# The FFN's down product turned round in a two-layer fusion kernel, with the third norm's transposes moved

## The chip, the cores and the metric

The kernel runs as one program on one core of one Trainium2 chip. The metric is the device time of one execution in microseconds (us); the figure quoted is the median of several. The core has five engines with a queue each: TensorE (PE, matmuls and transposes), VectorE (DVE), ScalarE (ACT), GpSimd (POOL) and SyncE (SP, which here only starts DMAs). They meet through semaphores.

## What is computed

32 samples of 36 image patches and 128 text tokens, 164 tokens of width 192, go through two transformer layers. All arithmetic that counts here is float32.

```python
h = concat(tok(x), txt)                               # (32, 164, 192)
h = h + attn0(norm(h))                                # 6 heads of 32
hid = gelu(norm(h) @ in_weight.T + in_bias)           # 768 wide
h = h + hid @ out_weight                              # the down product
h = h + attn1(norm(h))                                # causal, 12 heads of 16; query, key and value with bias
h = h + moe(norm(h))                                  # 8 experts, top 2, 8 groups of 656 tokens
```

The change concerns `hid @ out_weight` of layer 0 (768 to 192) and the start of layer 1's attention.

## The kernel before

The program has two blocks. The first is a loop over the 32 samples, the second the mixture of experts, which the change does not touch.

**The sample loop.** `batch_loop` (L549) runs a body 35 times, for i from 0 to 34; i from 4 to 29 is a loop of the machine, the others are written out. The body is a software pipeline: `runs(i, lag)` says whether sample i - lag is in range, and one body handles layer 0's attention of sample i (lag 0), the FFN of sample i - 1 (lag 1), layer 1's scores and softmax of sample i - 2 (lag 2), the rest of layer 1's attention and the router of sample i - 3 (lag 3), and the first norm, query, key and value of sample i + 1 (lag -1). The order of the work on every engine is written out by hand, one `body` for each engine: GpSimd L661, TensorE L772, VectorE L1141, ScalarE L1305. A sample's 164 tokens are two tiles of 82 partitions; the transposed activations (`x1T` to `x4T`) are two spans of 128 features, the second overlapping the first by 64.

**PSUM banks.** `USES` (L71 to L76) lists every use of a PSUM bank in one iteration, in the order of TensorE's queue: name, lag, bank. Before TensorE writes a bank, `free(name)` (L775) waits for the semaphore `taken` of the use of the same bank that came before. Before TensorE reads what another engine copied out, `have(pe, name, at)` (L360) waits for the same semaphore of that name. `full` says that TensorE is done with a bank. Each `wait` in the loop compares with a value in a register.

**TensorE's body in order** (lag in brackets): `scores0(0)` (0); `probs1(0)`, `probs1(1)` (3), transposes of layer 1's probabilities; query and key of layer 1 (2), L905 to L913, with `whole` (L729) and `rest` (L736); `probs1(2)`, `probs1(3)`; `scores0(1)`; `probs1(4)`, `probs1(5)` (L844); transposes x2T (1) and x1T (-1) (L721); `weigh1` (3, L870 and L875); `probs0(0)`, `probs0(1)` (0, L831); `scores1_early` (2, L806, L809); `probs0(2)`, `probs0(3)`; up product of the FFN (1, L729 and L736 with 128 weight columns); `proj1` (3, L883); `scores1_late(0)` (2, L818, L822); `weigh0` (0, L856); **the down product** (1, L960 to L968); `proj0` (0, L883); x4T's transposes (3, L721); `scores1_late(1)` (2); query, key, value of sample i + 1 and value of layer 1 (L729 to L748); **x3T's transposes** (1, L1002 to L1004); router logits (3, L1010).

**VectorE's body** around the change: `top0(0)` (L1070, maxima of the scores), copy of `probs1T_1` (L1109), norm of x1 (L1055), query and key of layer 1 with bias (L1166, L1172), copy of `probs1T_3`, `top0(1)`, copy of `probs1T_5`, `invert0(0)` (L1088, reciprocal of the softmax sums) and `over_sum0(0)` (L1098). GpSimd's `over_sum0(1)` (L652) waits for the same reciprocal, and `probs0(1)` waits for it. Later: copy of att0 (L1214), reciprocal of layer 1 (L1093), addition of the FFN result to `h` (L1062), its norm sums, addition of proj0's result (L1062), its sums, `top1(2)` (L1083), the third and second norm (L1055), k0 with its shift (L1132), value of layer 1 (L1240), copy of x3T (L1247), reciprocal, copy of the logits (L1256).

**ScalarE's body**: exponentials of the scores with their sums (`exps0` L1291, `exps1` L1301), copies out of PSUM (`take`, L1275), Gelu (L1334). After the Gelu: `exps1(1)`, copy of x4T, `exps1(2)`, q0 (L1345), v0.

**SyncE** waits for `taken["ffn"]` of the last sample (L629) before it loads the first expert's weights.

The down product, as it was:

```python
for t in range(2):
    for m in range(FM):                                       # FM = 6
        op = mm(b[0:HT, t * D:(t + 1) * D], hid[:, m, t * HT:(t + 1) * HT],
                ffn_out_s[:, m, :], start=(m == 0), stop=(m == FM - 1))
```

`mm(out, lhsT, rhs)`: the second operand is loaded as weights, the third streams. So 82 tokens stand and the 192 output features run, and the result has the tokens on the partitions. A float32 matmul shows as two records in the trace.

Of the kernel before, what the change touches and what calls it, by code (L numbers as in the profile page):

```python
# [23 lines left out]
T = NPATCH + NTXT  # L24
HT = T // 2
# [40 lines left out]
C_ROW = C_HALF + 8  # L66
# [4 lines left out]
USES = ([("scores0_0", 0, 0), ("probs1T_0", 3, 3), ("probs1T_1", 3, 4), ("q1", 2, 5), ("k1", 2, 6), ("probs1T_2", 3, 3), ("probs1T_3", 3, 4)]  # L71
# [19 lines left out]
def program(nc, patchesT, txt, tok_w, tok_bias, tok_b, wq, wk, wv, wo, anchor_w, anchors, lam,  # L91
# [22 lines left out]
    ones = con[:, C_ONES:C_ONES + 128]  # L114
    mask_bf = sb("mask_bf", [HT, 4 * HT], BF16)
# [72 lines left out]
    hid = cut(128, FM, T)  # L188
    batch_end = cur[0]
# [381 lines left out]
    with nc.Block() as blk:  # L571
# [131 lines left out]
        def _(pe):  # L703
# [68 lines left out]
            def body(i):  # L772
# [132 lines left out]
                if runs(i, 2):  # L905
                    wait(pe, taken["x3T"], at(-1))
                    q_bank, k_bank = free("q1"), free("k1")
                    whole(q_bank, w_attn_s, 0, x3T, 0, 2)
                    whole(k_bank, w_attn_s, D, x3T, 1, 2)
                    for m in range(2):  # L910
                        rest(q_bank, w_attn_s, 0, x3T, 0, 2, m)
                        k_op = rest(k_bank, w_attn_s, D, x3T, 1, 2, m)
                    k_op.then_inc(full["k1"], 1)  # L913
                if runs(i, 3):
                    probs1(2)
                    probs1(3)
# [43 lines left out]
                if runs(i, 1):  # L960
                    b = free("ffn")
                    have(pe, "hid_a", at)
                    have(pe, "hid_b", at)
                    for t in range(2):
                        for m in range(FM):
                            op = mm(b[0:HT, t * D:(t + 1) * D], hid[:, m, t * HT:(t + 1) * HT],  # L966
                                    ffn_out_s[:, m, :], start=(m == 0), stop=(m == FM - 1))
                    op.then_inc(full["ffn"], 1)  # L968
                if runs(i, 0):
                    have(pe, "att0", at)  # L970
                    project("proj0", att0, wo_s)
                if runs(i, 3):
                    wait(pe, x_made[3], at(-2))
                    turn("x4T", x4, free("x4T"))
# [27 lines left out]
                if runs(i, 1):  # L1002
                    wait(pe, x_made[2], at(0))
                    turn("x3T", x3, free("x3T"))  # L1004
# [13 lines left out]
        def _(dve):  # L1018
# [122 lines left out]
            def body(i):  # L1141
# [17 lines left out]
                if runs(i, 3):  # L1159
                    take_probs("probs1T_1", p1T_unit(1), probs_bank("probs1T_1"), at)  # L1160
                if runs(i, -1):
                    norm_apply(0, i + 1, at(2))
                if runs(i, 2):
# [11 lines left out]
                if runs(i, 3):  # L1175
                    take_probs("probs1T_3", p1T_unit(3), probs_bank("probs1T_3"), at)
# [68 lines left out]
                if runs(i, 1):  # L1245
                    need(dve, "x3T", at)
                    V.tensor_copy(x3T.rearrange("p c t -> p (c t)"), bank_of("x3T")[:, 0:2 * T]).then_inc(taken["x3T"], 1)  # L1247
# [21 lines left out]
        def _(act):  # L1269
# [35 lines left out]
            def body(i):  # L1305
# [31 lines left out]
                if runs(i, 2):  # L1337
                    exps1(1, at)
                if runs(i, 3):
                    take("x4T", x4T.rearrange("p c t -> p (c t)"), bank_of("x4T")[:, 0:2 * T], at)  # L1340
# [301 lines left out]
def constants():  # L1642
# [15 lines left out]
    c[:, C_ROW:C_ROW + GT] = (GT * (G - 1) + np.arange(GT))[None, :] * HT + p[:, None]  # L1658
    return c
# [64 lines left out]
```

## Time and profile before

| | us |
|---|---|
| median of 3 runs | 1655.9 (1653.82 to 1656.1) |
| the profiled execution | 1645.35 |
| its span, first to last instruction | 1643.6 |
| PE busy | 1540.4 (94% of the span) |
| DVE busy | 868.8 (53%) |
| ACT busy | 870.8 (53%) |
| POOL busy | 775.2 (47%) |

The mean granted TensorE clock is 0.96 of full speed. The sample loop takes the span up to some 1081 us, the mixture of experts the rest. Every time in the rows further down is in us from the span's start. In a row of a timeline stand the start, the time from the first instruction's start to the last one's end, the engine, the line, the operation, what it writes and reads, the shapes and the number of instructions. Matmuls overlap: a following row starts before the end of the one ahead, so the cost of a group is the distance from its start to the next group's start.

### The profile page before, as it was taken

To read this page: it belongs to the slowest core of one execution; us is meant where nothing else is said; L and a number is where in the kernel's file an instruction comes from. 1 tells how busy PE (TensorE), PEld (TensorE's weight loads), DVE (VectorE), ACT (ScalarE), POOL (GpSimd) and SP (SyncE) were. 2 spreads that over 40 slices of the span, in tenths; PEclk is the share of its full clock that TensorE was granted. 3 is DMA by queue.
4 is the path that set the end of the run, shared out by engine and by line. 5 is a ranking of instruction groups with operands and counts; after the bars stand their busy time and mean duration, and the time that the engine had idled before them with its cause. 6 is when DMAs were issued, how large, how long until landed. Compare 5 with 4: busy or idle time off the path is not lost. (4 is left out here: it accounts for less than half of the span.)

```text
span 1643.6 us, 39931 instructions
## 1 busy us (share of the span) xinstructions
PE 1540.4 (94%) x14640; PEld 1344.9 (82%) x14640; DVE 868.8 (53%) x2546; ACT 870.8 (53%) x3307; POOL 775.2 (47%) x692
## 2 busy tenths in 40 slices
PE   6799999999999999999999997769879999999994
PEld 6678888888888888888888886658879999999994
DVE  2477777777777777877877767543131120220100
ACT  1367677677677677776776773412222232333231
POOL 0234344343434434444343432606687777876365
PEclk9789999999999999999999997679989999999997
DMA  9994000000000000000000000264233333333322
GB/s 254 182 229 141 1 0 0 0 0 0 0 0 0 0 0 0 0 0 0 0 0 0 0 2 1 58 193 125 65 81 69 93 79 75 88 78 82 81 54 29
DMA packets 102296, 84.67 MB, mean 52 GB/s; under 512 B 33775, under 2 KB 96197, under 8 KB 102244
## 3 DMA queue, kind: packets, MB, share of 16 engines
q1 hardware_dynamic: 62668, 58.34, 14.3%
q0 software_dynamic: 33024, 16.67, 5.4%
q10 hardware_dynamic: 6552, 8.95, 1.7%
q8 instruction: 34, 0.56, 0.1%
q14 instruction: 18, 0.15, 0.0%
HBM read 39.92 MB, written 42.95 MB: 50 GB/s over the span
## 5 line engine op out<-in xcount | busy, mean ns | idle before, releaser
L1301 ACT ACTIVATE arena<-bank,arena 82x82 f32<-82x82 f32 (+1 forms) x768 | 263.7, 359 | 117.2 <-DVE arena L1083 117.2
L657 POOL TENSOR_TENSOR arena<-arena 82x492 f32<-82x492 f32 x180 | 178.4, 1004 | 241.2 <-DVE arena L1093 241.2
L1507 PE MATMUL bank<-arena 128*104 128x192 f32 x1536 | 265.2, 330 | 0.0
L1507 PEld LDWEIGHTS bank<-arena 128*104 128x104 f32 x1536 | 245.4, 170 | 15.8 <-issue 15.8
L1275 ACT ACTIVATE arena<-bank 82x492 f32<-82x492 f32 (+1 forms) x318 | 151.0, 525 | 178.3 <-PE bank L844 107.3
L1487 PE MATMUL bank<-arena 128*128 128x208 f32 (+1 forms) x1536 | 232.1, 351 | 0.0
L1487 PEld LDWEIGHTS bank<-arena 128*128 128x128 f32 (+1 forms) x1536 | 201.0, 191 | 16.3 <-issue 16.1
L644 POOL TENSOR_TENSOR arena<-arena,con 82x2 f32<-82x2 f32 x128 | 89.1, 696 | 255.2 <-DVE arena L1049 255.2
L544 POOL DMA_INDIRECT slots_in<-arena,to_slot_g x128 | 181.1, 1414 | 51.0 <-issue 50.0
L1425 POOL DMA_INDIRECT arena<-slots_out,from_slot_g x112 | 164.4, 1468 | 40.7 <-issue 38.9
L652 POOL TENSOR_TENSOR arena<-arena 82x492 f32<-82x492 f32 x64 | 92.6, 1463 | 156.3 <-DVE arena L1088 156.3
L1551 DVE SCALAR_TENSOR_TENSOR arena<-arena,h 82x192 f32<-82x192 f32 x56 | 19.8, 411 | 265.8 <-DMA arena<-slots_out,from_slot_g 265.8
L1301 ACT ACTIVATION_READ_ACCUMULATOR arena<-bank,arena 82x1 f32 x768 | 155.8, 203 | 0.0
L1588 ACT ACTIVATE arena<-bank 128x416 f32<-128x416 f32 (+1 forms) x256 | 89.5, 437 | 123.8 <-PE bank L1487 123.8
L729 PE MATMUL bank<-arena 128*96 128x164 f32 (+1 forms) x896 | 154.4, 314 | 0.0
L1291 ACT ACTIVATE arena<-bank,arena 82x164 f32<-82x164 f32 x384 | 144.6, 392 | 8.2 <-DVE arena L1070 8.2
L1083 DVE TENSOR_REDUCE arena<-bank 82x2 f32<-82x328 f32 (+1 forms) x288 | 125.0, 486 | 44.4 <-PE bank L809 41.2
L966 PE MATMUL bank<-arena 128*82 128x192 f32 x768 | 131.2, 328 | 3.3 <-ACT arena L1334 3.0
L729 PEld LDWEIGHTS bank<-arena 128*96 128x96 f32 (+1 forms) x896 | 131.6, 181 | 1.2 <-issue 0.5
L966 PEld LDWEIGHTS bank<-arena 128*82 128x82 f32 x768 | 114.1, 152 | 20.1 <-issue 9.2
L1606 ACT ACTIVATE arena<-bank 104x384 f32<-104x384 f32 x56 | 27.5, 490 | 171.7 <-PE bank L1507 171.7
L844 PE MATMUL bank<-con,arena 82*82 82x82 f32 x1152 | 106.9, 244 | 7.5 <-DVE arena L1109 7.2
(127 smaller groups left out, 2569.1 us busy)
## 6 DMA issues: line engine op xcount, KB each, us to landing
slots_in<-arena SPq DMA_DIRECT2D x1, 10088.0 KB, 62.6
arena<-slots_in SPq DMA_DIRECT2D x64, 157.6 KB
slots_out<-arena SPq DMA_DIRECT2D x1, 9984.0 KB, 88.7
slots_out<-arena ACTq DMA_DIRECT2D x56, 156.0 KB
arena<-in_wi SPq DMA_DIRECT2D x16, 384.0 KB, 6.1
arena<-in_wo_moe SPq DMA_DIRECT2D x8, 576.0 KB, 8.1
out<-arena SPq DMA_DIRECT2D x14, 240.0 KB
arena<-in_patchesT SPq DMA_DIRECT2D x2, 1296.0 KB, 10.5
```

Source lines behind the costliest of these rows:

```text
L544: nc.gpsimd.indirect_dma_start(out=slots_in, out_offset=bass.IndirectOffsetOnAxis(ap=to_slot_g[:, n:n + 1], axis=0), in_=xg[:, n % GT, :], ...
L657: op = P.tensor_tensor(rows, rows, inv, ALU.mult)
L729: mm(b[0:wide, m * T:(m + 1) * T], w[:, 1 - half, col + m * wide:col + (m + 1) * wide], xT[:, 1 - half, :], start=(m == 0), stop=False)
L844: op = tr(b[0:HT, j * HT:(j + 1) * HT], src, ident[0:HT, 0:HT])
L966: op = mm(b[0:HT, t * D:(t + 1) * D], hid[:, m, t * HT:(t + 1) * HT], ffn_out_s[:, m, :], start=(m == 0), stop=(m == FM - 1))
L1083: V.tensor_reduce(o, s, AX.X, ALU.max, negate=True).then_inc(nmax1_made[g], 1)
L1275: A(dst, src, ACT.Copy).then_inc(taken[name], 1)
L1291: op = A(p0[:, t, hd, :], bank[r][0:HT, m * T:(m + 1) * T], ACT.Exp, bias=nmax0[:, t, hd:hd + 1], accum_out=sum0[:, t, hd:hd + 1])
L1301: op = A(dst[:, hd, :], bank[r][0:HT, n * w:(n + 1) * w], ACT.Exp, bias=nmax1[:, t, hd:hd + 1], accum_out=sum1[:, t, hd:hd + 1])
L1425: P.indirect_dma_start(out=yg[:, n, :], out_offset=None, in_=slots_out, in_offset=bass.IndirectOffsetOnAxis(ap=from_slot_g[:, n:n + 1], ax ...
L1487: return mm(hid_banks[b][:, k * SLOTS:(k + 1) * SLOTS], wi_s[e][rows, c, m * 128:(m + 1) * 128], xinT[e % 2][rows, c, :], start=start, sto ...
L1507: op = mm(y_banks[e % 2][0:CT, t * D:(t + 1) * D], hidT[e % 2][:, m, t * CT:(t + 1) * CT], wo_moe_s[e][:, m, :], start=(m == 0), stop=(m = ...
```

## The change

The down product is turned: the FFN's output weights stand and the 164 tokens run. The first 128 output features take 6 matmuls with 128 weight columns. The other 64 features take 6 matmuls with 64 weight columns, three of them summed on partitions 0 to 63 and three on 64 to 127, in two column halves of the array. The second half of the hidden activations is waited for only at the fourth of the 6. The result stands transposed in PSUM (`ffnT`, bank 6); ScalarE copies it to a new SBUF tile `ffT` after `exps1(1)` and ahead of x4T's copy; after `proj0` TensorE brings it back into token order in bank 4 (`ffn`): for each token tile a transpose of the first 128 features and a matmul with `stacked`, a constant of two identities of 64 on top of each other, which also adds the two partial sums. VectorE's addition reads `ffn` from bank 4.

x3T's transposes leave the end of TensorE's body and stand in the next one, after `probs1(1)`, in bank 7 instead of 4, followed by `probs1(2)` and `probs1(3)`; query and key of layer 1 come after these. VectorE's copy of x3T moves with them, to a place after the copy of `probs1T_1`, and its copy of `probs1T_3` moves ahead of query and key. The router's logits go to bank 4 instead of 6. The constants grow by 64 columns.

```diff
-USES = (... ("probs1T_1", 3, 4), ("q1", 2, 5), ("k1", 2, 6), ("probs1T_2", 3, 3), ("probs1T_3", 3, 4)]
+USES = (... ("probs1T_1", 3, 4), ("x3T", 2, 7), ("probs1T_2", 3, 3), ("probs1T_3", 3, 4), ("q1", 2, 5), ("k1", 2, 6)]
...
-        + [("scores1_1", 2, 0), ("att0", 0, 5), ("ffn", 1, 6), ("proj0", 0, 7), ("x4T", 3, 5)]
-        + [("scores1_2", 2, 0), ... ("v1", 2, 3), ("x3T", 1, 4), ("logits", 3, 6)])
+        + [("scores1_1", 2, 0), ("att0", 0, 5), ("ffnT", 1, 6), ("proj0", 0, 7), ("ffn", 1, 4), ("x4T", 3, 5)]
+        + [("scores1_2", 2, 0), ... ("v1", 2, 3), ("logits", 3, 4)])
...
+    stacked = con[:, C_STACK:C_STACK + 64]
+    ffT = cut(128, 2 * T)
...
# TensorE
                 if runs(i, 2):
-                    wait(pe, taken["x3T"], at(-1))
+                    wait(pe, x_made[2], at(-1))
+                    turn("x3T", x3, free("x3T"))
+                if runs(i, 3):
+                    probs1(2)
+                    probs1(3)
+                if runs(i, 2):
+                    have(pe, "x3T", at)
                     q_bank, k_bank = free("q1"), free("k1")
...
-                if runs(i, 3):
-                    probs1(2)
-                    probs1(3)
...
                 if runs(i, 1):
-                    b = free("ffn")
+                    b = free("ffnT")
                     have(pe, "hid_a", at)
-                    have(pe, "hid_b", at)
-                    for t in range(2):
-                        for m in range(FM):
-                            op = mm(b[0:HT, t * D:(t + 1) * D], hid[:, m, t * HT:(t + 1) * HT],
-                                    ffn_out_s[:, m, :], start=(m == 0), stop=(m == FM - 1))
-                    op.then_inc(full["ffn"], 1)
+                    for m in range(FM):
+                        if m == 3:
+                            have(pe, "hid_b", at)
+                        mm(b[:, 0:T], ffn_out_s[:, m, 0:128], hid[:, m, :], start=(m == 0), stop=False)
+                    for m in range(3):
+                        for half in range(2):
+                            op = mm(b[64 * half:64 * half + 64, T:2 * T], ffn_out_s[:, m + 3 * half, 128:D],
+                                    hid[:, m + 3 * half, :], start=False, stop=(m == 2))
+                    op.then_inc(full["ffnT"], 1)
                 if runs(i, 0):
                     have(pe, "att0", at)
                     project("proj0", att0, wo_s)
+                if runs(i, 1):
+                    have(pe, "ffnT", at)
+                    b = free("ffn")
+                    for t in range(2):
+                        tr(b[0:HT, t * D:t * D + 128], ffT[:, t * HT:(t + 1) * HT], ident)
+                        op = mm(b[0:HT, t * D + 128:(t + 1) * D], ffT[:, T + t * HT:T + (t + 1) * HT], stacked,
+                                start=True, stop=True)
+                    op.then_inc(full["ffn"], 1)
...
-                if runs(i, 1):
-                    wait(pe, x_made[2], at(0))
-                    turn("x3T", x3, free("x3T"))
...
# VectorE
                     take_probs("probs1T_1", p1T_unit(1), probs_bank("probs1T_1"), at)
+                if runs(i, 2):
+                    need(dve, "x3T", at)
+                    V.tensor_copy(x3T ..., bank_of("x3T")[:, 0:2 * T]).then_inc(taken["x3T"], 1)
                 if runs(i, -1):
                     norm_apply(0, i + 1, at(2))
+                if runs(i, 3):
+                    take_probs("probs1T_3", p1T_unit(3), probs_bank("probs1T_3"), at)
                 if runs(i, 2):
                     need(dve, "q1", at)
...
-                if runs(i, 3):
-                    take_probs("probs1T_3", p1T_unit(3), probs_bank("probs1T_3"), at)
...
-                if runs(i, 1):
-                    need(dve, "x3T", at)
-                    V.tensor_copy(x3T ..., bank_of("x3T")[:, 0:2 * T]).then_inc(taken["x3T"], 1)
...
# ScalarE
                     exps1(1, at)
+                if runs(i, 1):
+                    take("ffnT", ffT, bank_of("ffnT")[:, 0:2 * T], at)
                 if runs(i, 3):
                     take("x4T", x4T ..., bank_of("x4T")[:, 0:2 * T], at)
...
+    c[p, C_STACK + p % 64] = 1.0
```

## Rows read from the trace of the kernel before

**Rows 1.** Windows: busy time of each engine, granted clock, DMA share, GB/s
```profile
core 0: us, PE busy (x) PEld busy (x) DVE busy (x) ACT busy (x) POOL busy (x), PEclk, DMA share, GB/s
240.00:900.00 660.00, 656.89 (x7602) 557.94 (x7599) 500.66 (x1431) 483.85 (x1981) 268.40 (x281) 1.00 0.00 0
1006.00:1013.00 7.00, 5.59 (x38) 4.55 (x41) 4.45 (x12) 1.02 (x2) 1.64 (x1) 0.50 0.01 2
1300.00:1637.00 337.00, 320.77 (x2122) 298.40 (x2120) 42.40 (x146) 98.41 (x251) 225.71 (x164) 0.99 0.32 72
```

**Rows 2.** Timeline of TensorE, first half of one iteration (start, us, engine line)
```profile
601.19 0.80 PE L794 MATMUL bank<-arena 32*82 32x164 f32 x12
...
602.80 1.29 PE L729 MATMUL bank<-arena 128*96 128x164 f32 x8
...
604.75 1.05 PE L844 MATMUL bank<-con,arena 82*82 82x82 f32 x12
605.73 0.80 PE L794 MATMUL bank<-arena 32*82 32x164 f32 x12
...
609.88 1.20 PE L831 MATMUL bank<-con,arena 82*82 82x82 f32 x12
```

**Rows 3.** Timeline of VectorE, first half of the same iteration
```profile
603.24 0.66 DVE L1109 COPY arena<-bank 82x492 f32<-82x492 f32 x1
...
604.87 1.02 DVE L1166 SCALAR_TENSOR_TENSOR arena<-bank,con,arena 96x328 f32<-96x328 f32 x2 [0.24 <-PE bank L736]
...
606.22 0.66 DVE L1109 COPY arena<-bank 82x492 f32<-82x492 f32 x1
606.80 1.30 DVE L1070 TENSOR_REDUCE arena<-bank 82x2 f32<-82x328 f32 x3
...
608.59 0.17 DVE L1088 RECIPROCAL arena<-arena 82x6 f32<-82x6 f32 x1
```

**Rows 4.** Timeline of GpSimd, 608.0 to 610.2 us
```profile
608.85 1.49 POOL L652 TENSOR_TENSOR arena<-arena 82x492 f32<-82x492 f32 x1 [4.62 <-DVE arena L1088]
```

**Rows 5.** Timeline of TensorE from 610.506 us: the second group of L831
```profile
610.48 0.60 PE L831 MATMUL bank<-con,arena 82*82 82x82 f32 x6
```

**Rows 6.** Timeline of TensorE, the down product and the iteration's end
```profile
618.42 1.31 PE L856 MATMUL bank<-arena 82*32 82x164 f32 x24
619.75 4.10 PE L966 MATMUL bank<-arena 128*82 128x192 f32 x24
623.68 1.47 PE L883 MATMUL bank<-arena 96*82 96x192 f32 x8
624.99 0.45 PE L721 MATMUL bank<-con,arena 82*128 82x82 f32 x4
...
630.24 0.50 PE L721 MATMUL bank<-con,arena 82*128 82x82 f32 x4
630.88 0.72 PE L1010 MATMUL bank<-arena 128*82 128x8 f32 x8
631.58 0.66 PE L794 MATMUL bank<-arena 32*82 32x164 f32 x9
```

**Rows 7.** Timeline of ScalarE, 623.4 to 627 us
```profile
623.57 0.21 ACT L1301 ACTIVATION_READ_ACCUMULATOR arena<-bank,arena 82x1 f32 x1
625.47 0.44 ACT L1275 ACTIVATE arena<-bank 128x328 f32<-128x328 f32 x1 [1.70 <-PE bank L721]
```

**Rows 8.** Timeline of VectorE, second half of the same iteration
```profile
622.11 0.48 DVE L1214 COPY arena<-bank 96x328 f32<-96x328 f32 x1
...
624.00 0.56 DVE L1062 TENSOR_TENSOR h<-bank,h 82x384 f32 x1
...
630.27 0.48 DVE L1132 TENSOR_TENSOR arena<-bank,arena 96x328 f32<-96x328 f32 x1
```

**Rows 9.** Timeline of TensorE, the FFN's up product of the same iteration
```profile
613.06 1.87 PE L729 MATMUL bank<-arena 128*128 128x164 f32 x12
614.86 1.10 PE L736 MATMUL bank<-arena 64*128 64x164 f32 x12
```

**Rows 10.** Timeline of TensorE in iteration 32, 994 to 1011 us
```profile
1006.60 2.96 PE L844 MATMUL bank<-con,arena 82*82 82x82 f32 x18 [6.90 <-DVE arena L1109]
```

More of the change, by code:

```diff
@@ L65 @@
 C_HALF = C_BASE + 128
-C_ROW = C_HALF + 8
+C_STACK = C_HALF + 8
+C_ROW = C_STACK + 64
 C_ALL = C_ROW + 8
-USES = ([("scores0_0", 0, 0), ("probs1T_0", 3, 3), ("probs1T_1", 3, 4), ("q1", 2, 5), ("k1", 2, 6), ("probs1T_2", 3, 3), ("probs1T_3", 3, 4)]
+USES = ([("scores0_0", 0, 0), ("probs1T_0", 3, 3), ("probs1T_1", 3, 4), ("x3T", 2, 7), ("probs1T_2", 3, 3), ("probs1T_3", 3, 4), ("q1", 2, 5), ("k1", 2, 6)]
         + [("scores0_1", 0, 0), ("probs1T_4", 3, 3), ("probs1T_5", 3, 4), ("x2T", 1, 7), ("x1T", -1, 6), ("att1", 3, 5),
@@ L1160, in body @@
                     take_probs("probs1T_1", p1T_unit(1), probs_bank("probs1T_1"), at)
+                if runs(i, 2):
+                    need(dve, "x3T", at)
+                    V.tensor_copy(x3T.rearrange("p c t -> p (c t)"), bank_of("x3T")[:, 0:2 * T]).then_inc(taken["x3T"], 1)
                 if runs(i, -1):
                     norm_apply(0, i + 1, at(2))
+                if runs(i, 3):
+                    take_probs("probs1T_3", p1T_unit(3), probs_bank("probs1T_3"), at)
                 if runs(i, 2):
@@ L1244, in body @@
                         v_bias_s.rearrange(mine, two=2, d=HD1), ALU.add).then_inc(taken["v1"], 1)
-                if runs(i, 1):
-                    need(dve, "x3T", at)
-                    V.tensor_copy(x3T.rearrange("p c t -> p (c t)"), bank_of("x3T")[:, 0:2 * T]).then_inc(taken["x3T"], 1)
                 if runs(i, 2):
```

2 rows, old and new, of the table USES are left out of this document.

## The prediction

> **What bounds the kernel now.** I read the windows first. In the middle of the batch loop TensorE is busy 656.89 of 660 us at a granted clock of 1.00 [rows 1], so the loop costs what TensorE's queue costs. Next I read the timeline of one iteration, engine by engine, at 601 to 632 us. The next iteration's first scores start at 631.58 after 601.19: 30.39 us an iteration [rows 2, 6]. From here S is 601.19, the start of the iteration.
>
> A full TensorE does not mean that nobody is close behind. Two places show it. At 610.48 TensorE starts the second group of layer 0's probability transposes, 0.14 us after GpSimd finishes their input at 608.85 + 1.49 = 610.34 [rows 4, 5]. Its first group began at 609.88 and half of the 0.98 us that 12 such records take (604.75 to 605.73) would have it ready at 610.37 [rows 2]. So TensorE already waits 0.1 us there. The wait ends a chain: query and key are out of TensorE (604.75), VectorE takes them at 604.87, works on to the reciprocal that ends at 608.59 + 0.17 = 608.76, and GpSimd starts at 608.85 [rows 2 to 4]. The second place is the end: VectorE finishes k0 at 630.27 + 0.48 = 630.75 [rows 8], 0.8 us before the next scores start. These two are what the change must not touch, and it touches both.
>
> **The product turned.** Removed: 24 records of 192 columns, 619.75 to 623.68, 3.93 us [rows 6]. Added, first, 12 records with 128 weight columns and 164 tokens: the rows hold the same shape, 613.06 to the next start at 614.86, 1.80 us [rows 9]. Then 12 records with 64 weight columns, in two column halves. Not in the trace; bounds: 24 records in three column groups take 1.31 us, so 12 take 0.66 [rows 6]; one at a time they take 1.80 like the full ones [rows 9]. I take two at a time, half of 1.80: 0.90. Then the way back, four transpose records with 128 moving columns: between 0.16 each (3.93/24, 192 columns) and 0.08 (0.98/12, 82 columns), 0.11 each; and four with 64 moving columns, like the router's (8 records from 630.88 to 631.58): 0.09 each [rows 2, 6]. Together 0.8. Sum 3.5 against 3.93: TensorE alone wins 0.43 us an iteration, 14 us in 32.
>
> **Its wait.** The way back needs ScalarE's copy of the partial result, and that copy stands behind the second-last exponentials. ScalarE's last instruction of these starts at 623.57 and frees the engine about 0.1 later; the copy has the shape of x4T's, 0.44 [rows 7]; with 0.14 until TensorE sees it, 624.3. The product itself would be done at 619.75 + 2.7 = 622.45. The cover is proj0, 1.31 us (623.68 to 624.99) [rows 6], but proj0 needs att0, which VectorE copies at 622.11 for 0.48 [rows 8]: it runs from 622.73 to 624.04. So the way back starts at 624.3, not earlier, ends at 625.1, and x4T's transposes come 0.1 us later than before (624.99) instead of 0.4 to 0.7 earlier. The gain is gone.
>
> **What is late next.** VectorE's addition of the FFN result moves from 624.00 to the last record's end, 624.3 + 0.7 + 0.2 = 625.2. Behind it VectorE has work without a gap: the addition's norm sums, the second addition and its sums, three maxima, four norm instructions, then k0 at 630.27, 6.27 us from the first addition's start, and its 0.48 [rows 8]. k0 is now taken at 625.2 + 6.75 + 0.14 = 632.1. The next scores wait for it; they started at 631.58. ScalarE's q0 hangs on the same maxima and comes at the same time. Second half: +0.5 us, although TensorE, without x3T's transposes, would be ready at about 631.0.
>
> **The moved steps.** x3T's transposes, 0.64 us (630.24 to 630.88), leave the end of the iteration [rows 6] and stand before layer 1's query and key, with probs1(2) and probs1(3) between. Before, query and key began at S + 1.61 (602.80). Now: transposes to S + 2.25; probs1(2) to 2.74; probs1(3) waits for VectorE's copy of probs1T_1, 603.24 + 0.66 = S + 2.71, and 0.14, so it runs from 2.85 to 3.34 [rows 2, 3]. Meanwhile VectorE, whose copies follow each other by 0.58 (606.22 to 606.80), does x3T's copy from S + 2.63. It has 328 columns like att0's, 0.48 [rows 3, 8], and is seen at 3.25: just in time. Query and key run from 3.3 to 5.3; they ended at 3.56 (604.75). VectorE takes them 1.7 us later. It has one copy less in front of the maxima, since probs1T_3's 0.58 (606.22 to 606.80) moved ahead [rows 3]. Left: 1.1 us later at the division, at GpSimd, and at TensorE's 610.48, which was already waiting for exactly this. First half: +1.1 us, of which 0.64 is the moved work and 0.5 idle.
>
> Queues passed: on VectorE x3T's copy now stands ahead of x1's norm, whose transposes stand behind query and key, scores0(1) and two transpose groups: nothing. On ScalarE the new copy delays x4T's by under 0.5 us, and the logits are last anyway. The x3T copy leaves VectorE's tail, after k0, where nothing waited for it. The logits' new bank waits for the FFN addition, some 5 us back, and probs1T_1 in turn for the logits' copy, three short instructions behind k0, while scores0(0) and probs1(0) run: I cost it at nothing, and at up to 0.2 us if those are slow. No DMA moves; the constants are 64 columns wider, in a load of under 1 MB ahead of the loop: nothing.
>
> **Sum.** 1.1 + 0.5 = 1.6 us for each of the 28 iterations in which all layers run (3 to 30): 45 us. Iterations 2 and 31 nearly so: 3. In iteration 32 TensorE sits 6.90 us behind VectorE's routing [rows 10]; query and key used to run ahead of that wait, 2 to 3.6 us of work, and now come behind it: +3. The rest of the tail is bound by ScalarE and VectorE: 0. Total +52 on the profiled 1645.35 us. The runs' median is 10.5 us higher; nothing says that the difference falls into the parts changed, so I add to the median: 1708.
>
> The bounds: 0.3 us an iteration either way, 9 us, for some ten waits that I place to a tenth or less, and 4 us either way for the tail. The narrow records: at 0.66 nothing changes, since the copy waits for ScalarE; singly, at 1.80, the product is done at 623.4, proj0 at 624.7, +0.4 us, 12 us in all.
>
> **Rivals.** (a) Only the late half holds: the query and key detour is absorbed, because VectorE starts its maxima earlier than I place them. Then 0.64 + 0.5: +35, 1691. The 0.14 us at 610.48 speaks against it. Chance 0.05. (b) The narrow records run singly: 1720. 0.05. (c) Faster: the back transposes never wait. Then TensorE's own sum decides, 0.43 x 32, 1642. The point from which it decides: ScalarE's copy done by 623.6, so that VectorE's chain has k0 ready by 631.1; but its exponentials run to 623.7 [rows 7]. 0.04. Beside it stands a rule of the Trainium skill, TensorEngine Tiling (Array Packing), Key Properties: changing the tiling mode drains the array. Each iteration gets one more change to column halves and one back; by that rule this case would lose part or all of its gain, 1642 to 1656. The step from the three-group records (618.42 + 1.31) to the full ones at 619.75 shows no more than 0.02 us for it [rows 6]. (d) Neither VectorE chain binds: x3T's 0.64 only changes its place, and the way back alone waits for ScalarE, +0.1 us an iteration: 1655.9 + 3 = 1659, same. 0.03. (e) The new idle time, under 2.5 us of 32 in pieces up to 1.1 us, costs TensorE its clock: at 1006 to 1013 us the granted clock was 0.50, 1.2 GHz, after an idle 6.90 us, and 18 transpose records from 1006.60 took 2.96 us, 0.16 each, instead of 0.08 [rows 1, 10]. Were it so in a tenth of the loop's 850 us, whose work would then take twice as long: +85, 1793. Against it: at 1300 to 1637 us TensorE is busy only 320.77 of 337 and keeps 0.99, nearly 2.4 GHz throughout [rows 1]. 0.03. The Trainium skill, TensorE: Matmul & The Clock Gate, A second HAM failure mode, tells of short idles between matmul groups that make the clock swing; by it this case would weigh more, and the row just named does not show it.
>
> **Numbers.** My forecast has 0.80. Alone it spans 1695 to 1721; the range goes out to (a) and a little over (b), 1690 to 1725, and leaves out (c) to (e), 0.10, and what little of the forecast lies beyond. Slower by over 0.2%: 0.80 + 0.05 + 0.05 + 0.03 = 0.93; same 0.03; faster 0.04. 0.2% is about what a measurement of this kernel can tell from no change.
>
> **What would show it.** Iterations of 32.0 us instead of 30.4. VectorE at q1 5.4 us after the first scores instead of 3.7. TensorE idle before the second probs0 group on GpSimd, before proj0 on att0, before the way back on ScalarE's copy, and about 1 us before the next scores on k0. Wrong if the turned product's last record comes over 3 us after its first, if the copy of its result starts before 623.5 of this iteration, or if VectorE shows gaps between the FFN addition and k0.

## The result, and the profile after

The changed kernel takes 1713.86 us, the median of 4 runs (1712.38 to 1726.81), against 1656.0 for the kernel before in the same job (1653.82 to 1657.78). The ratio is 1.0365, with a 95% interval of 1.0321 to 1.041. The profiled execution took 1712.41 us with a span of 1710.6; mean granted clock 0.946, before 0.960.

**Where the time came.** From the start of iteration 3 to that of iteration 31 the loop takes 906.8 us (117.77 to 1024.55), before 850.0 (115.44 to 965.40): +56.8. Ahead of it lie +2.3, behind it +7.9. That makes the +67.0 between the two spans (1710.6 and 1643.6).

The windows come first: the iteration from 571.5, then three pieces of the next one, then the middle of the loop. Columns as in [rows 1].

```profile
571.50:603.30 31.80, 30.13 (x355) 24.93 (x356) 23.08 (x67) 22.66 (x93) 12.40 (x13) 1.00 0.00 0
603.30:605.30 2.00, 2.00 (x28) 1.71 (x28) 1.56 (x6) 0.74 (x3) 1.60 (x2) 0.95 0.00 0
605.30:608.50 3.20, 3.20 (x20) 3.18 (x19) 2.35 (x6) 2.69 (x13) 1.19 (x2) 0.50 0.00 0
608.50:636.30 27.80, 26.27 (x311) 21.58 (x309) 19.24 (x56) 19.22 (x78) 9.61 (x10) 1.00 0.00 0
240.00:900.00 660.00, 626.11 (x7207) 522.71 (x7205) 473.09 (x1351) 460.05 (x1869) 253.44 (x267) 0.97 0.00 0
```

TensorE is busy 626.1 of 660 us where it was busy 656.9 [rows 1]: it now waits. And the clock is 0.97, which it was nowhere in the middle of the loop before. The first iteration runs at 1.00 throughout and takes 31.8 us. The second has 3.2 us at 0.50, which is 1.2 GHz, and takes 33.0. So it goes on: 31.82, 33.03, 31.82, 33.03. I read the two effects apart, the undisturbed iteration first. Its timeline on TensorE, as far as the change reaches, up to the next iteration's first scores and what follows them:

```profile
571.49 0.80 PE L797 MATMUL bank<-arena 32*82 32x164 f32 x12 [1.29 <-DVE arena L1146]
...
573.10 0.45 PE L724 MATMUL bank<-con,arena 82*128 82x82 f32 x4
573.51 1.36 PE L847 MATMUL bank<-con,arena 82*82 82x82 f32 x12
574.70 1.30 PE L732 MATMUL bank<-arena 128*96 128x164 f32 x8
575.93 0.80 PE L739 MATMUL bank<-arena 64*96 64x164 f32 x8
576.66 0.80 PE L797 MATMUL bank<-arena 32*82 32x164 f32 x12
...
580.15 0.76 PE L873 MATMUL bank<-arena 82*32 82x164 f32 x12 [0.16 <-DVE arena L1123]
...
582.34 0.82 PE L809 MATMUL bank<-arena 32*82 32x82 f32 x24
...
591.00 1.95 PE L972 MATMUL bank<-arena 128*128 128x164 f32 x12
592.88 1.06 PE L975 MATMUL bank<-arena 128*64 128x164 f32 x12
593.98 1.53 PE L886 MATMUL bank<-arena 96*82 96x192 f32 x8
595.49 0.31 PE L985 MATMUL bank<-con,arena 128*82 128x128 f32 x1
595.63 0.29 PE L986 MATMUL bank<-con,arena 128*82 128x64 f32 x2
595.76 0.27 PE L985 MATMUL bank<-con,arena 128*82 128x128 f32 x1
595.87 0.29 PE L986 MATMUL bank<-con,arena 128*82 128x64 f32 x2
596.00 0.45 PE L724 MATMUL bank<-con,arena 82*128 82x82 f32 x4
...
601.25 0.75 PE L1024 MATMUL bank<-arena 128*82 128x8 f32 x8
603.30 0.80 PE L797 MATMUL bank<-arena 32*82 32x164 f32 x12 [1.30 <-DVE arena L1146]
...
605.32 1.86 PE L847 MATMUL bank<-con,arena 82*82 82x82 f32 x12
606.98 2.06 PE L732 MATMUL bank<-arena 128*96 128x164 f32 x8
608.96 0.80 PE L739 MATMUL bank<-arena 64*96 64x164 f32 x8
```

S is now 571.49. Layer 1's scores (L809) are the seam between the halves: they start at S + 10.85, before at 611.01, S + 9.82. So the first half lost 1.03 us. From there to the next first scores it is 20.96, before 20.57 (611.01 to 631.58): the second half lost 0.39. The product takes 2.98 (591.00 to 593.98) and the way back 0.51 (595.49 to 596.00), 3.49 together for 3.93 [rows 6]. Of this 0.44 TensorE keeps 0.24: from the product's start to x4T's transposes it is 5.00 (591.00 to 596.00), before 5.24 (619.75 to 624.99 [rows 6]), since proj0 takes 1.51 to the next start and not 1.31. Behind it TensorE waits for ScalarE's copy of the result, which ends at 595.43:

```profile
594.99 0.44 ACT L1289 ACTIVATE arena<-bank 128x328 f32<-128x328 f32 x1
```

The 0.24 shows up as part of the 1.30 us of idle time ahead of the next scores, whose releaser is L1146, VectorE's k0. VectorE's timeline says why k0 is late:

```profile
576.78 1.02 DVE L1185 SCALAR_TENSOR_TENSOR arena<-bank,con,arena 96x328 f32<-96x328 f32 x2 [1.03 <-PE bank L739]
...
578.13 1.30 DVE L1084 TENSOR_REDUCE arena<-bank 82x2 f32<-82x328 f32 x3
579.35 0.66 DVE L1123 COPY arena<-bank 82x492 f32<-82x492 f32 x1
579.92 0.17 DVE L1102 RECIPROCAL arena<-arena 82x6 f32<-82x6 f32 x1
...
596.32 0.55 DVE L1076 TENSOR_TENSOR h<-bank,h 82x384 f32 x1 [1.00 <-PE bank L986]
...
598.10 0.55 DVE L1076 TENSOR_TENSOR h<-bank,h 82x384 f32 x1
...
599.83 1.30 DVE L1097 TENSOR_REDUCE arena<-bank 82x2 f32<-82x328 f32 x3
601.05 1.60 DVE L1069 TENSOR_SCALAR arena<-h,arena 82x192 f32 x4
602.58 0.48 DVE L1146 TENSOR_TENSOR arena<-bank,arena 96x328 f32<-96x328 f32 x1
```

Two chains. The first: VectorE idles 1.03 us for q1, takes it at S + 5.29 (before S + 3.68 [rows 3]), and is 1.03 us late from there on: its copy of `probs1T_5` starts at S + 7.86 and its reciprocal at S + 8.43 (before S + 6.83 and S + 7.40). TensorE meets this at weigh1's second part, which needs the copy: it starts 0.62 after the records ahead of it (579.53 to 580.15), before 0.29, as two rows of the kernel before show:

```profile
608.64 0.46 PE L875 MATMUL bank<-arena 82*32 82x82 f32 x12
608.93 0.74 PE L870 MATMUL bank<-arena 82*32 82x164 f32 x12
```

So of the first half's 1.03 us 0.59 is moved work (the first part of weigh1 starts at S + 7.45, before 608.05, S + 6.86), 0.33 stands at this wait, and the last 0.1 at the probability transposes behind it. The second chain: VectorE idles 1.00 us for the way back (L986), adds the FFN result at 596.32, and then has 6.26 us of work in one piece before k0 at 602.58. TensorE is through with the logits at 602.00 (601.25 + 0.75) and stands until 603.30.

The clock's price is in the last rows of TensorE: the twelve transposes at 605.32 take 1.66 to the next start and the eight full-height records of query and key 1.98, in the undisturbed iteration 1.19 and 1.23. Together 1.22; the iterations differ by 33.03 - 31.82 = 1.21.

### The profile page after: what moved, and what is told of

Its sections match the earlier page's. It is cut to its first block and busy times, and to the rows that moved or that the text cites. A ratio compares the mean times of both kernels' runs of the same rounds, so it can differ in the third digit from the quotient of the medians.

```text
span 1710.6 us, 40379 instructions
## 1 busy us (share of the span) xinstructions
PE 1555.2 (91%) x14832; PEld 1343.8 (79%) x14832; DVE 869.0 (51%) x2546; ACT 885.2 (52%) x3339; POOL 774.7 (45%) x692
## 5 line engine op out<-in xcount | busy, mean ns | idle before, releaser
L1289 ACT ACTIVATE arena<-bank 82x492 f32<-82x492 f32 (+3 forms) x350 | 167.6, 513 | 185.0 <-PE bank L847 133.6
L732 PE MATMUL bank<-arena 128*96 128x164 f32 (+1 forms) x896 | 165.0, 329 | 2.4 <-DVE arena L1177 1.4
L732 PEld LDWEIGHTS bank<-arena 128*96 128x96 f32 (+1 forms) x896 | 142.5, 193 | 3.6 <-DVE arena L1177 1.6
L847 PE MATMUL bank<-con,arena 82*82 82x82 f32 x1152 | 120.7, 260 | 15.7 <-DVE arena L1123 8.6
L847 PEld LDWEIGHTS bank<-con,arena 82*82 82x82 f32 x1152 | 98.2, 134 | 36.3 <-issue 14.1
L1123 DVE COPY arena<-bank 82x492 f32<-82x492 f32 x160 | 103.0, 659 | 10.2 <-PE bank L847 9.1
```

The lines of the kernel that those rows point to most:

```text
L732: mm(b[0:wide, m * T:(m + 1) * T], w[:, 1 - half, col + m * wide:col + (m + 1) * wide], xT[:, 1 - half, :], start=(m == 0), stop=False)
L847: op = tr(b[0:HT, j * HT:(j + 1) * HT], src, ident[0:HT, 0:HT])
L1123: V.tensor_copy(dst, src).then_inc(taken[name], 1)
L1289: A(dst, src, ACT.Copy).then_inc(taken[name], 1)
```

## The experiments

Ten more kernels were run, those of one job on the same chip. "Iteration" is the distance from one iteration's first scores to the next one's, in the middle of the loop. A "fall" is a stretch at half the clock, of about 3.4 us in the kernel after, seen as the pair of rows above.

| kernel | median, us | kernel before, us | ratio (95%) | iteration, us | falls, iterations 3 to 30 |
|---|---|---|---|---|---|
| after | 1713.86 | 1656.0 | 1.0365 (1.0321 to 1.041) | 31.82 | 14, +1.2 each |
| e1_moves_only | 1672.84 | 1652.9 | 1.013 (1.0102 to 1.0158) | 30.85 | 0 |
| e2_turn_only | 1697.04 | 1652.9 | 1.0264 (1.0237 to 1.0291) | 31.38 | 10, +1.6 each |
| e3_filled | 1703.21 | 1652.9 | 1.0303 (1.0277 to 1.0329) | 31.82 | 1 |
| e4_vector_tail | 1659.04 | 1652.9 | 1.0038 (1.0024 to 1.0052) | 30.46 | 0 |
| e5_all_early | 1649.72 | 1649.04 | 1.0002 (0.999 to 1.0015) | 30.17 | 0 |
| e6_straight_again | 1668.83 | 1649.04 | 1.0123 (1.0109 to 1.0138) | 30.78 | 0 |
| e7_half_filled | 1713.7 | 1649.04 | 1.04 (1.0385 to 1.0415) | 31.82 | in every second from 7 on |
| e8_early_copies | 1715.1 | 1649.04 | 1.0398 (1.0383 to 1.0414) | 31.53 | 15, up to +2.8 |
| e9_key_on_scalar | 1633.04 | 1653.05 | 0.989 (0.9865 to 0.9915) | 29.77 | 0 |
| e10_filled_less | 1703.87 | 1653.05 | 1.0308 (1.0267 to 1.035) | 31.82 | 3 from 5 on |

**The two parts alone.** e1 is the kernel before with x3T's transposes and query and key at their new places. e2 is the kernel after with these at their old ones.

In TensorE's body, e1 against before (and e2 against after with the signs turned; the entries of `USES` and VectorE's copies go along):

```diff
                 if runs(i, 2):
-                    wait(pe, taken["x3T"], at(-1))
+                    wait(pe, x_made[2], at(-1))
+                    turn("x3T", x3, free("x3T"))
+                if runs(i, 3):
+                    probs1(2)
+                    probs1(3)
+                if runs(i, 2):
+                    have(pe, "x3T", at)
...
```

> The kernel before with only the moved steps (x3T's transposes, query and key, the copies, the logits' bank); the down product stays as it was. Theory (two VectorE chains): the first half of an iteration is 1.1 us later, x3T's 0.64 us leave the second half and k0 is still in time, so 30.9 us an iteration against 30.4, no long idle and so no fall of the granted clock: about 1673 us. Rival (the turned product carries the whole loss): within 5 us of the kernel before, 1656 to 1661.

> The kernel before with only the turned down product; x3T's transposes, query and key and the logits' bank stay where they were. Theory: the way back starts at about the same time as in the changed kernel, VectorE's chain behind it is 1.2 us late, and x3T's transposes, still at the end of TensorE's body, wait for the third norm: 31.3 us an iteration, about 1682 us, perhaps with some falls of the clock. Rival (the moves carry the whole loss): 30.0 us an iteration, 1642 to 1656 us.

e1: 30.85 in every iteration, +0.47: the first half loses 1.04 (549.63 to layer 1's scores at 560.49) and the end wins the 0.57 of the transposes that left it. e2: 31.38 without a fall, +1.0. There x3T's transposes still stand at the end, and wait for the third norm that the late FFN addition pushed back; the logits, there still in bank 6, then wait until ScalarE has taken q0 (L1361) out of it. From e2's timeline of TensorE, the transposes and the logits:

```profile
593.34 0.51 PE L724 MATMUL bank<-con,arena 82*128 82x82 f32 x4 [0.81 <-DVE arena L1069]
594.41 0.72 PE L1024 MATMUL bank<-arena 128*82 128x8 f32 x8 [0.56 <-ACT arena L1361]
```

0.47 and 1.0 are near the 1.44 of both, as it happens: each part has its own wait, in another half of the iteration. e2 has ten iterations with a fall, at 1.63 us each; my 1682 had left these out, but for a "perhaps".

**The clock, by filling the wait.** e3 is the kernel after with 14 records ahead of the logits, multiplications of the identity by itself into an unused corner of the logits' bank. The logits come that much later, and the wait of 1.3 us behind them is that much shorter. Nobody reads the result, so they add work and take nothing away. e7 does it with 6 records, e10 with 10. `FILL` is 7, 3 and 5, and each of the products shows as two records.

```diff
                     b = free("logits")
+                    for n in range(FILL):
+                        mm(b[0:HT, 256:256 + HT], ident[0:HT, 0:HT], ident[0:HT, 0:HT], start=True, stop=True)
```

> The changed kernel with 14 records of idle TensorE work (identity times identity into unused columns of the logits' bank, about 1.0 us) ahead of the logits, where TensorE otherwise waits 1.3 us for k0. Nothing reads them. Theory (the idle time before the first scores makes the granted clock fall in every second iteration): every iteration takes 31.8 to 31.9 us, no stretch at half clock in the middle of the loop, about 1697 us. Rival (the falls have another cause): iterations still alternate between 31.8 and 33.0 us or get longer, 1712 us or more.

> The changed kernel with 6 idle records (0.43 us) ahead of the logits instead of 14. If what makes the clock fall is the length of the single wait before the first scores, 0.9 us of it are left, and I expect fewer falls or none, 1703 to 1708 us; if any wait of more than some tenths is enough, the falls stay in every second iteration, 1712 us. In either case undisturbed iterations take 31.8 us.

> The changed kernel with 10 idle records (0.72 us) ahead of the logits. About 0.6 us of the wait before the first scores are left, between e3_filled (0.3 us, no falls) and e7_half_filled (0.9 us, falls in every second iteration). If the wait's length in one piece counts, I cannot say on which side 0.6 lies; undisturbed iterations stay at 31.8 us either way, and the time is 1703 without falls, 1713 with all of them.

The waits of TensorE from 240 to 900 us, ahead of the first scores (us in total, times, longest). Of the kernel after:

```profile
PE bank L797 <- DVE arena L1146: 27.2, 21, 1.3
```

Of e7, with 6 records (the same two lines of code, shifted):

```profile
PE bank L800 <- DVE arena L1151: 18.0, 21, 0.9
```

Of e10, with 10:

```profile
PE bank L800 <- DVE arena L1151: 11.8, 21, 0.6
```

Of e3, with 14:

```profile
PE bank L800 <- DVE arena L1151: 5.7, 21, 0.3
```

The window of the same stretch for e7:

```profile
240.00:900.00 660.00, 635.43 (x7318) 532.72 (x7316) 472.33 (x1349) 459.18 (x1868) 253.19 (x266) 0.97 0.00 0
```

And for e3:

```profile
240.00:900.00 660.00, 646.28 (x7672) 538.99 (x7671) 480.71 (x1372) 468.95 (x1910) 257.45 (x270) 1.00 0.00 0
```

Without a fall the iteration takes 31.82 us in all four. What changes is how much of the wait TensorE spends idle: with 1.3 and 0.9 us a fall comes in every second iteration, with 0.6 in 3 of the 26 from 5 on (16, 21 and 26), with 0.3 in none of the middle. The clock is 0.97 in e7 as in after, and 1.00 in e3. So TensorE's idle time in this wait is the cause of the falls, and they are worth what stands between after and e3 up to the start of iteration 31: 1024.55 against 1010.54, 14.0 us. It would be 17, but e3 lost 3.2 more than after by the start of iteration 4, in a longer fall. Behind the start of iteration 31 e3 takes 4.6 us more than after, 3.4 of them in the last iterations (up to x4T's last transposes, 1132.13 against 1142.70), and no run says why. With the 3.2 this is more than the distance from the 1697 expected to the 1703 measured. Of the two cases expected, e7 came out as the one with all falls (1712) and e10 near the one without (1703). The Trainium skill, TensorE: Matmul & The Clock Gate, A second HAM failure mode, tells of short idles between matmul groups that make the clock swing; the alternating 0.50 and 1.00 in the windows of the kernel after agree with that.

**The k0 chain, by reordering VectorE.** e4 is the kernel after; VectorE makes both additions, then the last maxima, then the norm sums and k0, and leaves the second norm for the next iteration, ahead of q1. e8 is the kernel after with only two copies earlier: att0's ahead of the fourth norm, and the copy of `ffnT` by VectorE instead of ScalarE, right behind its maxima. e5 has both. The end of VectorE's body in e4:

```diff
                 if runs(i, 1):
                     add_rows("ffn", i - 1, at)
-                    norm_stats(2, i - 1, stats_made[2])
-                    norm_var(2, stats_made[2], at(0), at(0))
                 if runs(i, 0):
                     add_rows("proj0", i, at)
-                    norm_stats(1, i, stats_made[1])
-                    norm_var(1, stats_made[1], at(1), at(1))
                 if runs(i, 2):
                     top1(2, at)
+                if runs(i, 1):
+                    norm_stats(2, i - 1, stats_made[2])
+                    norm_var(2, stats_made[2], at(0), at(0))
+                if runs(i, 0):
+                    norm_stats(1, i, stats_made[1])
+                    norm_var(1, stats_made[1], at(1), at(1))
-                if runs(i, 1):
-                    norm_apply(2, i - 1, at(0))
-                if runs(i, 0):
-                    norm_apply(1, i, at(1))
...
                     take_k0(bank_of("k0"))
+                if runs(i, 1):
+                    norm_apply(2, i - 1, at(0))
```

And the copy of `ffnT` in e8 and e5 (ScalarE's goes):

```diff
                     top1(1, at)
+                    need(dve, "ffnT", at)
+                    V.tensor_copy(ffT, bank_of("ffnT")[:, 0:2 * T]).then_inc(taken["ffnT"], 1)
```

> The changed kernel with VectorE's second half in another order: both additions first, then the last maxima, then the norm sums, k0 ahead of the third norm, and the second norm in the next iteration ahead of query and key. Same work. Theory (k0 and the last exponentials behind the FFN addition set the next start): the wait of 1.3 us before the first scores goes, the 0.5 us of the first half stays, 30.6 us an iteration at full clock, about 1670 us. Rival (the detour of query and key costs more than I place): over 31.2 us an iteration, over 1690.

> The changed kernel with only the two copies moved (att0 and ffnT on VectorE where it is idle), the rest of VectorE's order as in the changed kernel. Theory (the way back's start sets VectorE's chain and so k0 and the next start): the way back comes 0.6 us earlier and the whole iteration with it, 31.2 us, with the wait for k0 still over 1 us and the falls of the clock still there: about 1695 us. Rival (k0 hangs on something else): 31.8 us, no change.

> The kernel e4_vector_tail, and in it the two copies of the turned product's stage on VectorE where it is idle: att0 ahead of the fourth norm, ffnT behind the second maxima instead of on ScalarE behind its exponentials. Theory: the waits ahead of proj0 (0.36 us) and ahead of the way back (0.3 us) both go, 29.8 to 29.9 us an iteration against 30.46, about 1642 us, below the kernel before. Rival (the first half's waits on GpSimd and VectorE set the pace, the second half only waits for them): 30.4 us, no change.

In e4 the FFN addition still waits for the way back, and k0 still ends the chain, but with 4.76 us between them (540.20 to 544.96) instead of 6.26. From e4's timeline of VectorE:

```profile
540.20 0.55 DVE L1076 TENSOR_TENSOR h<-bank,h 82x384 f32 x1 [0.88 <-PE bank L986]
...
544.96 0.49 DVE L1146 TENSOR_TENSOR arena<-bank,arena 96x328 f32<-96x328 f32 x1
```

TensorE's first scores follow the logits without a wait (545.25 and 545.93), the iteration takes 30.46, and the falls are gone. That is better than the 30.6 and 1670 expected. Of the 58 us of the change 6 are left (1.0038, still slower than before): 52 hung on this one order on VectorE, 38 of them by the iteration's length (28 x 1.36), the rest in the main by the clock. e8 takes 0.29 off the undisturbed iteration, half of the 0.6 expected: ahead of proj0 0.11 (0.99 for the narrow records, after 1.10), ahead of the way back 0.14 (1.37 behind proj0, after 1.51) and 0.04 in it. And its total, 1715 and not 1695, does not follow at all: the wait ahead of the first scores stays at 1.3 us (26.1 in 20), the mean clock goes down to 0.936, and iterations of 32.7 and up to 34.3 us stand between those of 31.53. A shorter chain bought nothing while the wait was left. With the wait gone, in e5, the same two copies are worth 0.29 again (30.46 to 30.17), where 29.8 to 29.9 and 1642 us were expected: 1649.72 came, the time of the kernel before. e5 starts iteration 31 3.1 us ahead of it (962.30 against 965.40) and takes 9.6 us more from there on.

**The turned product by itself.** e6 is e5 with the old product in bank 6, no way back and no copy.

```diff
-                    for m in range(FM):
-                        if m == 3:
-                            have(pe, "hid_b", at)
-                        mm(b[:, 0:T], ffn_out_s[:, m, 0:128], hid[:, m, :], start=(m == 0), stop=False)
...
+                    for t in range(2):
+                        for m in range(FM):
+                            op = mm(b[0:HT, t * D:(t + 1) * D], hid[:, m, t * HT:(t + 1) * HT],
+                                    ffn_out_s[:, m, :], start=(m == 0), stop=(m == FM - 1))
```

> The kernel e5_all_early with the down product as it was before (24 records of 192 columns, no copy, no way back). Theory (turned, the product costs TensorE 2.6 us and 0.5 for the way back against 3.9, and it need not wait for the second half of the Gelu): 0.8 to 1.0 us more an iteration, 30.8 us, about 1670. Rival (the turned product is worth nothing even without its waits): the same time as e5_all_early.

30.78 against 30.17: where the way back and proj0 need not wait, turning the product is worth 0.61 us an iteration, 19 us in all (1668.83 against 1649.72 on the same chip). That is less than the 0.8 to 1.0 expected of e6, and more than the 0.43 that the prediction gave TensorE alone: from the product's start to x4T's transposes e5 takes 4.71 (589.64 to 594.35) and e6 5.24 (600.05 to 605.29), and the step ahead of the product takes 1.25 in e5 and 1.33 in e6, which waits there for both halves of the hidden activations.

**A faster version.** What e5 keeps from the first half is the wait for VectorE's copy of `probs1T_5` (L1123), behind q1, k1 and the maxima: 0.17 us of idle time in the profile's count, 0.62 from start to start. e9 is e5 with the key taken by ScalarE, and in iteration 32 the routing of the first tokens moved behind VectorE's copy of x3T, since TensorE's query and key wait for that copy.

```diff
# ScalarE, behind probs1T_2; VectorE's addition for the key goes
+                if runs(i, 2):
...
+                    need(act, "k1", at)
+                    for m in range(2):
+                        op = A(k1[:, m, :], bank_of("k1")[0:DH, m * T:(m + 1) * T], ACT.Identity,
+                               bias=qk_bias_s[:, 1, m:m + 1])
+                    op.then_inc(taken["k1"], 1)
```

> The kernel e5_all_early with two more steps. Layer 1's key is taken out of PSUM by ScalarE (two Identity activations with the bias, in its idle 2 us) instead of VectorE, so that VectorE reaches its second maxima and the copy of probs1T_5 0.4 us earlier; and the routing of group 0 runs in iteration 32 behind x3T's copy instead of at the end of 31. Theory (what is left of the first half's waits are TensorE's 0.3 us on probs1T_5 and 0.07 us on GpSimd, both behind VectorE's query and key): 29.8 us an iteration against 30.17, and 2 to 3 us less in the tail, about 1637 us, 10 to 12 below the kernel before. Rival (another wait takes their place, on the copy of probs1T_1 or on ScalarE's later exponentials): 30.1 us, about 1647.

Measured 1633.04, 20 us below the kernel before where 10 to 12 were expected: ratio 0.989 (0.9865 to 0.9915), a difference of 1.1% with the whole interval below 1. The same window of its loop:

```profile
240.00:900.00 660.00, 656.94 (x7908) 552.65 (x7903) 510.23 (x1462) 510.55 (x2066) 277.20 (x288) 1.00 0.00 0
```

TensorE is busy 656.9 of 660 as it was before the change, but an iteration is 29.77 instead of 30.38. Weigh1's second part starts 0.28 behind the records ahead of it (567.48 to 567.76), so the wait is gone, and the change's 0.6 us is on the path. The old product in e9's order was not run. e9 starts iteration 31 at 946.40, 19.0 us ahead of the kernel before, and keeps that to the end (the rest is 678.6 us, before 678.2). The moved routing shows in the last iterations: from the start of iteration 31 to x4T's last transposes it is 115.6 us, in e5 118.7.

## Why the forecast came out as it did

The forecast was 1708 for a measured 1713.86, by +52 on the kernel before where the medians differ by 58 and the profiled executions by 67. Of its steps:

**The waits in the loop: the chains were right, the sizes nearly, one place was wrong.** 32.0 us an iteration was forecast and 31.82 is measured where the clock holds. The first half was put at +1.1 and is +1.03, by the chain named: q1 at S + 5.29 (forecast 5.4), the division and GpSimd 1.03 later (580.18, S + 8.69, before 608.85, S + 7.66):

```profile
580.18 2.88 POOL L655 TENSOR_TENSOR arena<-arena 82x492 f32<-82x492 f32 x2 [5.50 <-DVE arena L1102]
```

But the forecast let TensorE wait the 0.5 us at the second probs0 group, for GpSimd. It waits at a place that the forecast did not name, ahead of that, at weigh1's second part for the copy of `probs1T_5` from the same chain: 0.33 of the 0.44 that are not moved work. The second half was put at +0.5 and is +0.39. The way back costs 0.51 and not 0.8: I had counted four records for its two transposes; they show as one each (L985), and the four steps take 0.11 to 0.14. TensorE's gain is not all gone, as the forecast had it: x4T's transposes come 13.66 us behind layer 1's first scores, before 13.98, which is 0.3 earlier in this half where 0.1 later was forecast. The FFN addition, which needs the way back's last record, comes 0.2 earlier than forecast: TensorE sees ScalarE's copy sooner (0.06 behind its end, not 0.14), and the addition follows the way back's start by 0.83 and not 0.9. From it to k0 it is 6.26, forecast 6.27, and the scores start 0.24 behind k0's end, forecast 0.14. The 28 iterations give 28 x 1.42 = 40 for the 45.

**The narrow records run two at a time**, as taken: 0.99 from 580.43 to proj0 at 581.42 in e9, where nothing waits (forecast 0.90; 1.10 in after, with a little of the forecast wait for att0), and rival (b) falls. The change to column halves costs 0.08 us at most: 1.88 for the twelve full records from 591.00 to the narrow ones, where the up product's twelve take 1.80 [rows 9]. The change out of them has at most the 0.09 by which the narrow ones exceed half of 1.80, an estimate. Rival (c) had weighed this with the rule of the Trainium skill, TensorEngine Tiling (Array Packing), Key Properties, that a change of the tiling mode drains TensorE; by these numbers the trace leaves it at most 0.17 us in an iteration, and the turned product won its 0.61 all the same.

**The step that failed is the clock, which the forecast had only as rival (e).** The sum had no term for it. I gave it 0.03, priced it as a tenth of the loop at half speed, and argued against it from one row: 0.99 at 1300 to 1637 us, in which TensorE is idle 16 of 337 us [rows 1]. I read that row wrongly. From 1300 to 1600 TensorE is busy 298.5 of 300 us, with one wait of 1.2 us, at a granted clock of 1.00. The other 14.7 us of idle time lie behind its last matmul, from 1622.3 on, and there the granted clock does fall: 0.71 from 1625 to 1630 and 0.50 from 1630 to 1637. So the row says nothing for a loop with a gap of 1.3 us at the same place in each iteration, which my own sum had foreseen ("about 1 us before the next scores"). The falls came in every second iteration: 14 x 1.2 = 17 us, 5% of the time in the loop at half speed and far from the 85 us of the rival, yet the second-largest term. The right forecast was not one case or the other but the waits plus a term for the clock they cost. e3, e10 and e7 show the cause by what is left of the wait; e2 has falls too, at another pair of waits, of 0.8 and 0.6 us.

**The end.** Forecast 3 for iteration 32 and 1.5 for 31; measured +7.9 from the start of iteration 31 on. Up to VectorE's routing it is 1.3, and query and key do stand behind it as said:

```profile
1067.08 1.04 PE L847 MATMUL bank<-con,arena 82*82 82x82 f32 x6 [8.46 <-DVE arena L1123]
1067.92 2.42 PE L732 MATMUL bank<-arena 128*96 128x164 f32 x8
...
1074.82 0.77 PE L873 MATMUL bank<-arena 82*32 82x164 f32 x12
```

Of the kernel before, weigh1's start:

```profile
1011.94 1.32 PE L870 MATMUL bank<-arena 82*32 82x164 f32 x12
```

From the wait's end to weigh1 it takes 7.74 us, before 5.34 (1006.60 [rows 10] to 1011.94): +2.4. Up to x4T's last transposes it is +4.0 in all (1024.55 to 1142.70, before 965.40 to 1079.57), so the tail of the loop came within 1 us of its 4.5. The remaining 3.9 us lie behind these, nearly all in the experts, which the change does not touch: 567.9 us to the end, before 564.0. Over the twelve traces that stretch takes 563.0 to 569.1, and e4, e5 and e6, close relatives, have it at 564.7, 569.1 and 564.8. So 3.9 lies within what executions differ by there; no run shows it to be the change's.

**Adding to the median.** The profiled execution before was 10.5 us under its median, the one after 1.5. Runs of the kernel before differ in the same way and together with their mean clock (1646.27 at 0.960, 1657.86 at 0.952 in one job), which is why the profiled difference of 67 and the medians' 58 do not agree. So the nearness of 1708 to 1713.86 owes something to that: the waits came 5 us smaller than forecast, the clock, the loop's start and everything behind it some 20 us larger, and the medians stand 9 us closer together than the two executions that I summed over.

## What to carry to other kernels

A saving on the busiest engine is worth nothing until the engine behind it has been asked when it can deliver: here 0.6 us an iteration of TensorE came out only after VectorE's work between the late input and k0 had been cut by 1.5 us and its first half relieved of the key. Where an edit puts a wait of about a microsecond into every iteration of a loop in which TensorE was full, add to its price what the clock may take. Look for half-speed stretches in short windows, not at the mean of a long one, and before a row is used as evidence on idle time, see where in it the idle time lies. And a wait that cannot be removed can be filled: idle work worth 1 us in it gave 10 us back.

## What was not expected of the hardware

One wait of 0.9 to 1.3 us in each iteration, with TensorE otherwise busy, brought a stretch at 1.2 GHz into every second one. It does not fall in the wait but behind it, in full work: TensorE is busy 2.00 of the 2.00 us from 603.30, and the clock goes down near the end of these. With 0.6 us of the wait left it happened in 3 of the 26 iterations from 5 on, with 0.3 us in none of them. So the effect is not in proportion: filling a third of the wait (e7) gave nothing back, filling half (e10) or three quarters (e3) nearly everything. Nor does each such wait bring a fall: the undisturbed iterations have the same 1.3 us ahead of them, and iteration 3 has a wait of 1.68 us ahead of it in after and in e3 alike, where a fall follows in e3 and none in after. In e2, with waits of 0.8 and 0.6 us next to each other, one fall cost 1.6 us instead of 1.2, since it came over other records: the eight of query and key at 596.72 take 2.16 us to the next start at 598.88. And in e8, where the wait is as long as in after and the distance between two of them 0.29 us shorter, there were more falls and longer ones. Why, no run here tells.
